# Turning the wide heads' probabilities and the second norm by DMA instead of TensorE, with the reciprocal applied in place

**Trace summary.** The page is one execution under the profiler, slowest core; times in us unless marked ns, Lnnn a source line. Parts: engine busy times, 40 slices in busy tenths (PEclk is TensorE's granted clock), DMA queues, the critical chain, the costliest instruction groups (busy, mean ns, idle before and its releaser), DMA issues.

```text
span 1483.4 us, 20171 instructions; the slowest of 8 cores (1473.7 to 1483.4 us)
## 1 busy us (share of the span) xinstructions
PE 1308.9 (88%) x7301; PEld 632.0 (43%) x7433; DVE 566.6 (38%) x900; ACT 350.0 (24%) x648; POOL 226.2 (15%) x193
## 2 busy tenths in 40 slices
PE   2268893799989989999999999999999999999993
PEld 1135452355554434444444444444444444444441
DVE  6648718698750000141141141132132132132197
ACT  4547743455642211100100100100100100100131
POOL 1123430143423000000000000000000000000067
PEclk9999995799989999999999999999999999999997
DMA  9996339133209946706706706705705705702157
GB/s 234 277 241 216 140 93 181 20 114 115 87 30 157 164 62 101 126 1 95 132 1 95 133 1 95 133 0 94 133 0 93 135 0 92 135 0 38 44 204 239
DMA packets 45663, 157.85 MB, mean 106 GB/s; under 512 B 5504, under 2 KB 16384, under 8 KB 38144
## 3 DMA queue, kind: packets, MB, share of 16 engines
q0 software_dynamic: 31696, 86.72, 36.4%
q1 hardware_dynamic: 13872, 69.84, 13.9%
HBM read 226.49 MB, written 16.78 MB: 164 GB/s over the span
## 4 chain that ended last, share of the span: by engine, by line
PE 76%; DMA 8%; DVE 5%; issue 5%; ACT 3%; POOL 0%; DVEq 0%; POOLq 0%; ACTq 0%; SPq 0%
PE PSA L854 28%; PE PSA L839 28%; PE PSA L588 6%; PE PSA L613 5%; DMA arena<-xb 3%; PE PSA L538 2%; DMA arena<-we 2%; DMA arena<-wu 2%; DMA arena<-wq 2%; PE PSA L531 1%; PE PSA L577 1%; PE PSA L606 1%; PE PSA L663 1%; PE PSA L757 1%; ACT arena L1266 1%
## 5 line engine op out<-in xcount | busy, mean ns | idle before, releaser
L854 PE MATMUL PSA<-arena 128*128 128x512 bf16 x2007 | 442.6, 379 | 8.5 <-DVE arena L1057 5.0
L839 PE MATMUL PSA<-arena 128*128 128x512 bf16 x2007 | 441.3, 379 | 4.1 <-ACT arena L1134 1.1
L854 PEld LDWEIGHTS PSA<-arena 128*128 128x128 bf16 x2048 | 200.1, 98 | 249.7 <-issue 10.8
L839 PEld LDWEIGHTS PSA<-arena 128*128 128x128 bf16 x2048 | 200.1, 98 | 244.4 <-issue 3.7
L1068 DVE TENSOR_TENSOR arena<-PSA,arena 128x512 f32<-128x512 f32 x256 | 176.8, 691 | 231.4 <-PE PSA L854 231.2
L1266 ACT ACTIVATE arena<-PSA 128x1024 bf16<-128x1024 f32 x64 | 65.5, 1024 | 771.4 <-PE PSA L839 771.4
L1057 DVE TENSOR_TENSOR arena<-arena 128x1024 bf16<-128x1024 bf16 x64 | 44.3, 693 | 505.6 <-ACT arena L1266 505.6
L588 PE MATMUL PSA<-arena 128*128 128x512 bf16 x500 | 112.9, 385 | 4.8 <-DMA arena<-we 4.1
L613 PE MATMUL PSA<-arena 128*128 128x512 bf16 x367 | 96.1, 385 | 18.3 <-DMA arena<-wq 14.2
L507 POOL DMA_DIRECT2D arena<-wu x59 | 31.4, 533 | 430.9 <-PE PSA L839 430.9
L867 DVE BATCH_NORM_STATS2 stat<-arena 128x6 f32<-128x512 f32 x128 | 78.9, 679 | 24.8 <-DMA arena<-xb 24.6
(11 more groups left out here) (128 smaller groups left out, 928.6 us busy)
## 6 DMA issues: line engine op xcount, KB each, us to landing
arena<-xb SPq DMA_DIRECT2D x40, 1024.0 KB, 8.7
arena<-wu POOLq DMA_DIRECT2D x64, 512.0 KB, 13.1
arena<-wd POOLq DMA_DIRECT2D x8, 4096.0 KB, 30.9
arena<-we POOLq DMA_DIRECT2D x4, 2048.0 KB, 27.0
x1sp<-arena SPq DMA_DIRECT2D x8, 1024.0 KB, 4.3
arena<-x1sp SPq DMA_DIRECT2D x8, 1024.0 KB, 7.2
out<-arena SPq DMA_DIRECT2D x14, 512.0 KB, 3.8
arena<-wq POOLq DMA_DIRECT2D x8, 512.0 KB, 14.9
```

The source lines that it names most:

```text
L839: op = e.matmul(pv(512 * pb, 512), wub[m % NWU][:, k, :], xn2Tv[:, k, 512 * seg:512 * (seg + 1)], start=(k == 0), stop=(k == KD - 1))
L854: op = e.matmul(pv(512 * (4 + c), 512), hv[:, k, 128 * tt:128 * (tt + 1)], wdb[g % 2][:, k, 512 * c:512 * (c + 1)], start=(k == 0), stop=( ...
```

**Starting point.**

| what | value |
|---|---|
| time, median of 3 runs | 1489.75 us (1489.42 to 1490.79) |
| profiled execution, slowest core: span | 1483.4 us |
| spans of the 8 cores in it | 1473.7 to 1483.4 us |
| TensorE busy | 1308.9 us, 88% |
| VectorE busy | 566.6 us, 38% |
| ScalarE busy | 350.0 us, 24% |
| GpSimd busy | 226.2 us, 15% |
| mean granted TensorE clock | 0.970 |
| first and last start of a wide step's score reduction (L1018, 32 of them) | 270.1 and 423.8 us |
| start of the eighth tile's output projection | about 436 us |
| start of the expert product | 443.0 us |

**Computes.**

```python
def reference(x, ...):
    # attention: 16 query heads over 4 key heads, 48 pooled + 1024 local keys
    scores = (einsum('bhqd,bhkd->bhqk', q_sem, k_sem2) + einsum('bhqd,bhkd->bhqk', q_geo, k_geo2)) / sqrt(32)
    scores = where(k_pos <= pos, scores, NEG_INF)
    probs = softmax(scores, axis=-1)
    x = x + einsum('bhqk,bhkd->bhqd', probs, v2) @ Wo
    # feed-forward on the second layer norm
    h = layernorm(x)
    routing_weights, _ = top_k(h @ gate_w, 2)
    y = square(relu(h @ up_w)) @ down_w + (h @ expert_weight) * sum(routing_weights)
    return x + layernorm(y)
```

**Modification.** The matmul transposes of the probabilities and of the second norm, the PSUM copies behind them, and the diagonal matrix leave. SyncE issues one DMA transpose for the probabilities of each head and two for each norm tile. VectorE multiplies the probabilities by the reciprocal sums in place before that, and clears the probability buffers once ahead of the steps. The product with the values is one step later (`PVLAG = 4` for 3) and alternates between two PSUM banks, as does the output projection. The stores of the residual to `x1sp` and the loads of the next residual tiles are issued by GpSimd and no longer by SyncE. The gate of a tile waits for the DMAs; the last gate stands ahead of the last expert tile of the first chunk.

```diff
+        Pb = [av(8.375 + 2.25 * i, 1152, BF16) for i in range(3)]
+        PTs = [av(15.125 + 2.25 * i, 1152, BF16).rearrange("p (t q) -> p t q", t=9) for i in range(3)]
-        diagb = [av(21.5 + 0.25 * i, 128, BF16) for i in range(2)]
...
# SyncE
+            def turn_norm(tt):
+                e.wait_ge(s_xn2b, tt + 1)
+                e.dma_start_transpose(out=xn2Tv[:, :, 128 * tt:128 * (tt + 1)], in_=xn2b).then_inc(d_xh, 16)
+            def turn_remainder(tt):
+                e.wait_ge(s_lo, tt + 1)
+                if tt >= 1:
+                    e.wait_ge(s_gl, tt)
+                e.dma_start_transpose(out=xloT, in_=xn2lob).then_inc(d_xl, 16)
+            for a in range(NWS):
+                if 0 <= a - 1 < NW:
+                    n = a - 1
+                    e.wait_ge(s_wd, n + 1)
+                    if n >= 3:
+                        e.wait_ge(s_wv, n - 2)
+                    e.dma_start_transpose(out=PTs[n % 3][:, 0:wloc(n) + 1, :], in_=Pb[n % 3][:, 0:128 * (wloc(n) + 1)]
+                                          ).then_inc(d_pt[n % 3], 16)
+                tt, seg = side(a, 5)
+                if seg == 0:
+                    turn_norm(tt)
+                tt, seg = side(a, 8)
+                if seg == 0:
+                    turn_remainder(tt)
...
# GpSimd, behind the addition and the remainder of each tile
+                e.wait_ge(s_x1b, tt + 1)
+                e.dma_start(out=x1sp[128 * tt:128 * (tt + 1)], in_=xqt[tt % 3]).then_inc(d_x1s[tt % 3], 16)
+                if tt + 3 < NQT:
+                    e.wait_ge(d_x1s[tt % 3], 16 * (tt // 3 + 1))
+                    e.dma_start(out=xqt[tt % 3], in_=IN['xb'][512 * (tt + 3):512 * (tt + 3) + 128]
+                                ).then_inc(d_xp[tt % 3], 16)
...
# TensorE: the transposes leave
-                for i in range(cnt):
-                    kt = kt0 + i
-                    op = e.matmul(pv(512 * wbank(n, g) + 128 * i, 128, 0, wrows(n, kt)),
-                                  Pb[n % 3][:, 128 * kt:128 * kt + wrows(n, kt)], diagb[n % 2],
-                                  start=True, stop=True)
-                op.then_inc(s_wt)
...
+                    e.wait_ge(d_pt[n % 3], 16 * (n // 3 + 1))
...
# VectorE
-                    e.tensor_copy(PTs[n % 3][:, 0:512], pv(512 * wbank(n, 0), 512)).then_inc(s_wtd)
...
-                    e.tensor_scalar(out=diagb[n % 2], in0=identb[:], scalar1=col(80 + n % 2), scalar2=None,
+                    e.tensor_scalar(out=Pb[n % 3][:, 0:w], in0=Pb[n % 3][:, 0:w], scalar1=col(80 + n % 2), scalar2=None,
                                     op0=ALU.mult).then_inc(s_wd)
...
# ScalarE
-                if 0 <= a - 2 < NW:
-                    probabilities_out(a - 2, 1)
...
-                        e.wait_ge(s_wt, wgb[n - 2])
+                        wait_probabilities_turned(e, n - 3)
```

More of the change, by code:

```diff
@@ L217, in build_program @@
         negS = [av(4.1875 * i, KTW, F32) for i in range(2)]
-        Pb = [av(8.375 + 2.09375 * i, KTW, BF16) for i in range(3)]
-        PTs = [av(14.75 + 2.25 * i, 1152, BF16) for i in range(3)]
-        diagb = [av(21.5 + 0.25 * i, 128, BF16) for i in range(2)]
+        Pb = [av(8.375 + 2.25 * i, 1152, BF16) for i in range(3)]
+        PTs = [av(15.125 + 2.25 * i, 1152, BF16).rearrange("p (t q) -> p t q", t=9) for i in range(3)]
         OTv = av(22, 8 * 1024, BF16).rearrange("p (m c) -> p m c", m=8)
@@ L254, in build_program @@
         d_xq = [sem(f"d_xq{i}") for i in range(3)]
+        d_xp = [sem(f"d_xp{i}") for i in range(3)]
         d_x1s = [sem(f"d_x1s{i}") for i in range(3)]
@@ L274, in build_program @@
         s_nt, s_nte, s_nv, s_no = sem("s_nt"), sem("s_nte"), sem("s_nv"), sem("s_no")
-        s_ws, s_wm, s_wp, s_wr, s_wd, s_wt, s_wtd, s_wta, s_wv, s_wov = (
-            sem("s_ws"), sem("s_wm"), sem("s_wp"), sem("s_wr"), sem("s_wd"), sem("s_wt"), sem("s_wtd"),
-            sem("s_wta"), sem("s_wv"), sem("s_wov"))
+        s_ws, s_wm, s_wp, s_wr, s_wd, s_wv, s_wov = (
+            sem("s_ws"), sem("s_wm"), sem("s_wp"), sem("s_wr"), sem("s_wd"), sem("s_wv"), sem("s_wov"))
+        d_pt, d_xh, d_xl = [sem(f"d_pt{i}") for i in range(3)], sem("d_xh"), sem("d_xl")
         s_wo, s_x1, s_xn2b, s_lo, s_x1b = sem("s_wo"), sem("s_x1"), sem("s_xn2b"), sem("s_lo"), sem("s_x1b")
-        s_gtr, s_gt, s_gl, s_top, s_gate = (sem("s_gtr"), sem("s_gt"), sem("s_gl"), sem("s_top"),
-                                            sem("s_gate"))
+        s_gl, s_top, s_gate = sem("s_gl"), sem("s_top"), sem("s_gate")
         s_we, s_y0, s_up, s_h, s_hs, s_dn, s_y = (sem("s_we"), sem("s_y0"), sem("s_up"), sem("s_h"),
@@ L331, in build_program, with wait_probabilities_turned @@
         NW, NSIDE = 32, 7
-        NWS = NW + 3
+        PVLAG = 4
+        NWS = NW + PVLAG
         wloc = lambda n: 4 if n < 16 else 8
         wcols = lambda n: 128 * wloc(n) + NPOOL
[L335 to L343, removed]
+        pvcol = lambda n: 512 * (3 + n % 2)
+        gcol = lambda tt: 512 * 5
+        pbank = lambda tt, seg: (6, 7, 3, 4)[seg] if tt == NSIDE else 6 + seg % 2
         def side(a, lag):
             return ((a - lag) // 4, (a - lag) % 4) if lag <= a < lag + 4 * NSIDE else (None, None)
[L349 to L361, removed]
+        def wait_probabilities_turned(e, n):
+            e.wait_ge(d_pt[n % 3], 16 * (n // 3 + 1))
         ocut = lambda tt: 1024 if tt < NQT - 1 else 1536
@@ L394, in sync_program @@
             e.dma_start(out=betv, in_=IN['betab']).then_inc(d_bet, 16)
[L395 to L401, removed]
+            def turn_norm(tt):
[20 more added lines that the diff above has]
+                    turn_remainder(tt)
+            turn_norm(NSIDE)
+            turn_remainder(NSIDE)
             e.wait_ge(s_up, 2 * NM_UP)
@@ L479, in gpsimd_program @@
                 if tt >= 1:
-                    e.wait_ge(s_gtr, 8 * tt)
+                    e.wait_ge(d_xl, 16 * tt)
                 e.tensor_tensor(out=xn2lob, in0=xn2f, in1=xn2b, op=ALU.subtract).then_inc(s_lo)
+                e.wait_ge(s_x1b, tt + 1)
[4 more added lines that the diff above has]
+                                ).then_inc(d_xp[tt % 3], 16)
             e.wait_ge(s_wv, NW)
@@ L527, in tensor_program @@
         def tensor_program(e):
[L528 to L533, removed]
             def output_projection(tt, seg, bank):
@@ L540, in output_projection @@
                 op.then_inc(s_wo)
[L542 to L548, removed]
             def gate(tt):
-                e.wait_ge(s_gt, 8 * tt + 8)
+                e.wait_ge(d_xh, 16 * (tt + 1))
+                e.wait_ge(d_xl, 16 * (tt + 1))
+                if tt >= 1:
+                    e.wait_ge(s_top, tt)
                 for k in range(KD):
@@ L747, in tensor_program @@
             for a in range(NWS):
+                if 0 <= a - PVLAG < NW:
+                    n = a - PVLAG
+                    m, half = n % 16 // 2, n % 2
+                    kvh = 2 * (m // 4) + half
+                    wait_probabilities_turned(e, n)
+                    if n >= 2:
+                        e.wait_ge(s_wov, n - 1)
+                    for kt in range(wloc(n) + 1):
+                        sz, vt = (NPOOL, 8) if kt == wloc(n) else (128, kt)
+                        op = e.matmul(pv(pvcol(n), 128, 64 * half, 64 * half + 64),
+                                      V2v[0:sz, vt, 64 * kvh:64 * kvh + 64], PTs[n % 3][0:sz, kt, :],
+                                      start=(kt == 0), stop=(kt == wloc(n)))
+                    op.then_inc(s_wv)
                 if a < NW:
@@ L758, in tensor_program @@
                                  stop=(i < wloc(n) // 4 - 1))
-                    e.matmul(pv(512 * i, 512), identb[:], wmk[:, 512 * (j - 6):512 * (j - 5)], start=False, stop=True)
+                    e.matmul(pv(512 * i, 512), identb[:], wmk[:, 512 * (j - 6):512 * (j - 5)], start=False,
+                             stop=True)
                     e.matmul(pv(128 * wloc(n), NPOOL), q, KT2[ps, m // 4, LW:KTW], start=True, stop=True
                              ).then_inc(s_ws)
-                if 0 <= a - 2 < NW:
-                    e.wait_ge(s_wd, a - 1)
-                    for g in range(2):
-                        probability_transposes(a - 2, g)
                 gt, gs = side(a, 11)
                 if gs == 0:
-                    e.wait_ge(s_wov, a - 3)
                     gate(gt)
@@ L773, in tensor_program @@
                         e.wait_ge(s_wov, 16)
[L774 to L803, removed]
+                    if a >= 2:
+                        e.wait_ge(s_x1, a - 1)
+                    output_projection(tt, seg, pbank(tt, seg))
             e.wait_ge(s_wov, NW)
             e.wait_ge(s_wm, NW)
-            e.wait_ge(s_wtd, NW)
-            e.wait_ge(s_wta, wgb[NW] - NW)
             e.wait_ge(s_x1, 28)
             for seg in range(4):
-                output_projection(7, seg, (6, 3, 4, 5)[seg])
+                output_projection(7, seg, pbank(7, seg))
```

(62 more changed lines are left out.)

**Outcome.** Run time went up by 0.9%.

| what | before | after |
|---|---|---|
| time, median | 1490.27 us | 1503.72 us |
| ratio after / before, 95% interval | | 1.009 (1.0075 to 1.0105) |
| profiled execution: span of the slowest core | 1483.4 us | 1502.0 us |
| spans of the 8 cores | 1473.7 to 1483.4 us | 1474.4 to 1502.0 us |
| median core: first wide score reduction | 270.4 us | 274.0 us |

A forecast was written before the change was run, and what follows sets the result against it. The prediction took TensorE and VectorE as both nearly full in the wide steps, VectorE becoming the limit: 29 us saved over 32 steps, some 5 us back, expert stage unchanged, so 1489.75 - 24, about 1466 us, range 1445 to 1570.

The forecast's parts named there:

- a rival that did not happen: Wide steps: DMA transposes at a quarter of the plain rate, 60 GB/s, lengthen them about 80 us, to 1570 us; slower: 0.41.
- The 24 us of gain: Whole kernel: 29 us saved over 32 wide steps, some 5 us given back behind them, from 1489.75 to about 1466 us.
- The expert stage was to keep its length: Stage behind the wide steps: unchanged, since DMA engines are full (share 1.01) and weights arrive no sooner relative to its start.
- The scaling of the probabilities on VectorE: Wide steps: 0.37 us for 560 columns and 0.7 us for 1072, replacing a diagonal of about 0.5 us.
- VectorE's relief: Wide steps: a copy of 0.69 us a step leaves VectorE; relief 0.8 us an early step, 0.5 us a late one.
- VectorE was to become the limit: Wide steps: VectorE limits; its relief and vanished transpose waits give about 0.9 us a step, 29 us over 32.
- The last heads' way through the DMA: Behind the last wide step: the last heads each pass through a DMA before the last products, some 5 us back.
- The transposes' rate: Late wide steps: 2.2 MB per four steps hides at 240 GB/s, taking 9 of about 20 us; not below about 110.

**Why the prediction was wrong.**

The prediction forecast 1466 us, 24 us faster; the change made the kernel 13 us slower. The time lies within the range only because that reached up to 1570 us for a rival that did not happen. The main cause of the slower kernel is the transpose of the eighth tile's norm remainder: it was issued together with weight loads and took 23 to 35 us to land, and TensorE, which runs its program in order, stood before the gate product that needs it for 25 us on the slowest core. With those loads held until it had landed, and nothing else changed, the kernel took 1484.72 us against 1485.74 us of the kernel before (ratio 0.999), where the change itself has 1.009. That explains the loss of 13 us. The 24 us of gain that did not come are mostly missing in the wide steps, the 32 attention heads done one at a time: they got 13 us shorter and not 29.

- The expert stage was to keep its length, since the DMA engines are full there. This step failed, and it decided the sign. A full queue was read as a reason for no change, when it was a warning: the change puts two transposes, on which TensorE waits, into that very stretch. The expert product grew from 121.5 to 133.8 us on the median core and from 118.5 to 140.1 us on core 0. The trace before had TensorE waiting only 0.7 to 4.1 us for weights there, so the stage was hardly bound by them.
- The scaling of the probabilities on VectorE was sized at 0.37 and 0.7 us, by the time of a norm's operation. This step failed too. Undisturbed it takes 0.37 and 0.50 us, but the mean was 1.19 us and the sum 38 us, where the sizes forecast 17. VectorE's relief, a copy of 22 us, was used up: it was busy 52.2 of 64 us as against 52.7. The diagonal matrix that VectorE made for each head before took 0.53 us in the mean and 0.25 at least; the prediction took the mean for the price of the work, and it hid the same wait. With GpSimd's addition and remainder cut to 64 of 2048 columns and the up-projection loads held, every scaling took at most 0.51 us and the wide steps were 13 us shorter than with those loads held alone; part of that may be due to the remainder being ready earlier. The Trainium skill (SBUF — State Buffer, the section on the two separate sides) says that VectorE and GpSimd share one port pair as an exclusive lock for the whole of an instruction, if VectorE's runs in a 2-port mode or has two SBUF inputs. By that rule the scaling waits, and the reduction from PSUM does not; the trace agrees (2.20 us and 1.26 us beside the same addition).
- VectorE was to become the limit, with a gain of 0.9 us a step, 29 us over 32. The gain was 12.6 us from the first to the last reduction. VectorE was a limit, but not the only one: TensorE waited 8.4 to 12.2 us for it and 5.9 to 17.2 us for transposes. Six of the eight remainders' transposes left out gave 4 us and left the regular late steps at 4.5 to 5.0 us; the scaling moved to ScalarE gave 4 us as well, since TensorE then waited for DMA transposes; both together gave 15 us (all with the up-projection loads held). Two limits lay close together, and the sum looked at one.
- The last heads' way through the DMA was to cost "some 5 us" behind the last step: measured 6 us, 18.8 to 25.0 on the median core. The prediction gave no rows for that figure, so its closeness is luck.
- The transposes' rate, which no row showed, was taken to be above 110 GB/s, so that they hide. The rate was right: 20 ns of an engine for a packet of 256 bytes is some 200 GB/s over 16 engines, and in the wide steps of core 0 the engines were 0.83 to 0.97 busy without setting the regular step. Hidden they were only in part, by the waits above. What was left out is how long one takes to land beside other traffic. The rival in the prediction, a rate so low that the wide steps grow and the kernel takes 1570 us, had the right sign and the wrong place: the wide steps got shorter.
- The clock wasn't in the sum at all. TensorE's granted clock in the late wide steps fell from 0.97 to 0.82, as its busy time fell from 59.6 to 50.1 of 64 us, and the projection's matmuls went from 401 to 445 ns. Between the first and the last reduction those matmuls kept TensorE busy for 61.3 to 64.7 us, by core, where it was 53.2 to 56.2: some 8 us of the relief went back there. What that did to the kernel's time was not separated by a run.

The last remainder took 33 to 35 us to land on one core of each neighbouring pair (0, 2, 5, 7) and 23 us on the other, so that TensorE waited 24 to 25 us and 13 to 14 us. Why was not tried; by each core's own time the one that waited longer had issued it 6 to 8 us later. The kernel's time is that of the slowest core, so the longer wait counts.

**What to carry to other kernels.**

Moving work from TensorE to DMA turns a few hundred nanoseconds with a known end into a wait whose end depends on what else the DMA engines carry: look for the one transfer that is issued beside bulk loads, see who stands in order behind it, and hold the loads that aren't urgent. Price a VectorE operation from a row that overlaps the same GpSimd work, and when the least and the mean of such a group differ by a factor of two, find out why before it is made longer. When two limits lie close, taking either away shows little, and only both together show what each hid.

**What the runs showed of the hardware.**

- DMA transposes of 2-byte data went in 256-byte packets, 20 ns of an engine each in the mean when alone and 66 ns beside 4.1 MB of plain transfers. A remainder of 512 KB landed in 4.3 us at best, 7.7 us in the median and 34.8 us at worst on core 0. The Trainium skill (DMA: Bandwidth & Descriptors, on queues, rings and completion order) says that each DMA engine goes round between queues packet by packet. The turns themselves are not seen here. What the trace shows is that over 35 us the transposes moved 0.84 MB in 3344 packets, and the other queue 4.12 MB in 1318.
- SyncE's queue was occupied by issuing a transpose for 1.2 us at least and for 30.6 us at worst (core 0).
- A VectorE `tensor_scalar` between SBUF tiles of bf16 waited for a running GpSimd `tensor_tensor` to end, and took up to 2.8 us for 0.5 us of work; reductions and additions that read PSUM beside the same operation kept their 1.26 and 0.69 us.
- TensorE's granted clock, which has the levels 1.2 and 2.4 GHz, was lower where the engine had gaps: 0.97 of full speed in 64 us with 59.6 us busy, 0.82 in 64 us with 50.1 busy, 0.57 in 26 us with 14.6 busy, and 0.55 in 30 us with 4.7 busy.
